# First attention: four heads in 32 rows, scores of two pairs as four row tiles, maxima added by a product with ones

**Profile.** One profiled execution on the slowest core, in us unless ns is written; L12 is line 12 of the kernel. 1 busy time (PEld: TensorE's weight loads), 2 busy tenths in 40 slices (PEclk: granted clock), 3 DMA queues, 4 the chain that ended last, 5 costly groups with the idle time before them and its releaser, 6 DMA issues.

```text
span 372.3 us, 8660 instructions; the slowest of 8 cores (367.4 to 372.3 us)
## 1 busy us (share of the span) xinstructions
PE 340.0 (91%) x3280; PEld 249.0 (67%) x3280; DVE 200.8 (54%) x445; ACT 157.1 (42%) x515; POOL 135.7 (36%) x239
## 2 busy tenths in 40 slices
PE   0579999999999999999999844999999999999995
PEld 0447667686666666766667533787977777777774
DVE  3254555556566666565665552342336566656673
ACT  0304333233324343333433412332368777776781
POOL 4253554335546456444345155311222203320200
PEclk9999999999999999999999985899999999999997
DMA  6990000000000000000000000000000000000000
GB/s 135 261 332 20 2 4 0 8 2 2 2 0 2 4 0 3 2 4 2 2 2 0 2 3 0 0 2 0 2 1 2 2 10 11 11 10 3 11 10 19
DMA packets 3609, 8.21 MB, mean 22 GB/s; under 512 B 464, under 2 KB 2768, under 8 KB 3312
## 3 DMA queue, kind: packets, MB, share of 16 engines
q1 hardware_dynamic: 3568, 7.66, 7.3%
HBM read 7.00 MB, written 0.66 MB: 21 GB/s over the span
## 4 chain that ended last, share of the span: by engine, by line
PE 89%; DMA 4%; DVE 2%; POOL 1%; issue 1%; ACT 1%; SPq 1%; POOLq 0%; ACTq 0%
PE scores L592 11%; PE scores L613 9%; PE bank L562 6%; PE scores L1352 4%; PE bank L629 4%; PE scores L1349 4%; PE bank L563 4%; DMA VEC<-in_vectors 4%; PE scores L1365 4%; PE bank L634 4%; PE bank L933 3%; PE bank L1402 3%; PE bank L603 2%; PE bank L602 2%; PE bank L648 2%; PE bank L1324 2%
## 5 line engine op out<-in xcount | busy, mean ns | idle before, releaser
L414 ACT ACTIVATE pT_a<-scores 128x1024 f32<-128x1024 f32 (+1 forms) x40 | 41.0, 1025 | 79.1 <-PE scores L613 79.1
L338 POOL TENSOR_TENSOR kB_a<-kT_a,marks_sb 128x512 f32<-128x512 f32 (+1 forms) x40 | 40.5, 1012 | 91.6 <-ACT kT_a L393 91.5
L441 DVE TENSOR_REDUCE negmax_a<-scores 128x8 f32<-128x1024 f32 (+1 forms) x40 | 47.6, 1190 | 12.1 <-PE scores L592 11.9
L592 PE MATMUL scores<-kB_a,qT_a 64*128 64x512 f32 (+1 forms) x160 | 45.3, 644 | 3.7 <-POOL kB_a L338 3.7
L1137 ACT ACTIVATE pT_a<-scores,negmax_l 128x116 f32<-128x116 f32 (+1 forms) x128 | 44.7, 355 | 7.7 <-DVE negmax_l L1203 6.6
L1203 DVE TENSOR_REDUCE negmax_l<-scores 96x2 f32<-96x256 f32 (+1 forms) x64 | 26.2, 410 | 28.4 <-PE scores L1349 15.4
L448 DVE TENSOR_TENSOR qB_a<-bank,marks_sb 128x512 f32<-128x512 f32 x40 | 27.6, 690 | 25.7 <-PE bank L603 25.7
L613 PE MATMUL scores<-qB_a,kT_a 64*128 64x512 f32 (+1 forms) x160 | 41.2, 591 | 0.0
L484 DVE RECIPROCAL rec_a<-bank 128x128 f32<-128x128 f32 (+1 forms) x24 | 23.0, 958 | 31.0 <-PE bank L634 24.8
L392 ACT ACTIVATE qT_a<-bank 128x128 f32<-128x128 f32 x40 | 11.1, 276 | 53.1 <-PE bank L563 33.1
L613 PEld LDWEIGHTS scores<-qB_a,kT_a 64*128 64x128 f32 (+1 forms) x160 | 15.0, 183 | 17.3 <-issue 17.1
(11 more groups left out here) (169 smaller groups left out, 738.5 us busy)
## 6 DMA issues: line engine op xcount, KB each, us to landing
ff_pack_sb<-in_ff_pack SPq DMA_DIRECT2D x1, 1685.0 KB, 19.1
last_pack_sb<-in_last_pack SPq DMA_DIRECT2D x1, 1360.0 KB, 21.2
self_pack_sb<-in_self_pack SPq DMA_DIRECT2D x1, 832.0 KB, 9.0
cross_pack_sb<-in_cross_pack SPq DMA_DIRECT2D x1, 832.0 KB, 15.5
VEC<-in_vectors SPq DMA_DIRECT2D x1, 640.0 KB, 14.1
out<-yt_l SPq DMA_DIRECT2D x8, 80.0 KB, 1.6
X<-in_x SPq DMA_DIRECT2D x1, 480.0 KB, 12.2
ctxT<-in_ctxT SPq DMA_DIRECT2D x1, 360.0 KB, 14.8
```

Of the source, the lines that this page charges most:

```text
L338: pool.tensor_tensor(kB[:, n % 2, :, 0:nk], kT[:, n % SLOTS, 0:nk].unsqueeze(1).broadcast_to([128, 4, nk]), mask.unsqueeze(2).broadcast_to ...
L414: act.activation(pT[0:nk, n % 4, :], S2[0:nk, :], ACT.Exp, scale=scale).then_inc(p_ready, 1)
L441: dve.tensor_reduce(negmax[:, n % 2, :, 32:36], src, AX.X, ALU.max, negate=True).then_inc(max_ready, 1)
L592: last = pe.matmul(S1[:, 512 * a:512 * a + 512].rearrange("p (m n) -> p m n", m=4)[:, :, 0:nk], qT[rows, n % SLOTS, :], kB[rows, n % 2, :, ...
```

**Old kernel.**

- median of 3 runs: 372.64 us (372.07 to 374.92)
- the profiled execution: 374.03 us
- its span on the slowest core: 372.3 us (cores: 367.4 to 372.3)
- TensorE busy: 340.0 us, 91%
- VectorE busy: 200.8 us, 54%
- ScalarE busy: 157.1 us, 42%
- GpSimd busy: 135.7 us, 36%
- granted TensorE clock, mean over cores: 0.974 to 0.979

**Computes.**

```python
h1 = _ln(x, n1_g, n1_b)
x = _attn(h1, h1, q1, k1, v1, o1_w, o1_b, heads) + x        # 128 keys
h2 = _ln(x, n2_g, n2_b)
x = _attn(h2, context, q2, k2, v2, o2_w, o2_b, heads) + x   # 120 keys
# _attn: softmax(q k^T / sqrt(8)) v, all heads, then @ wo + bo
```

**Modification.** A quad is now held in 32 rows, without rows for ones and maxima. An item's first four quads are projected at once: queries are one product of 128 columns (and its tail of 32 input rows), keys another. The fifth quads of both items are made by four column tiles of 32 (`project_tails`). So a duo has three *units* of projection instead of five pairs. Weight packs shrink accordingly.

GpSimd masks both keys and queries, a unit at a time (`place_keys`, `place_queries`).

`scores(n1, n2)` issues `S1` of pair `i + 3` and `S2` of pair `i` interleaved, each with two row tiles of 32 rows; as pairs alternate between rows 0 to 63 and 64 to 127, they are four row tiles, each with its own bank. Behind them the negated maxima are added to `S2` by a product of ones with `maxB`, in FP32R. `turn_max` turns the maxima by one transpose, and VectorE masks them into `maxB` (`place_max`, 64 partitions).

`weighted` is split into `values` and `sums`, which stand one behind the other. Every engine's order is rewritten: the tail's values move from phase 0 to phase 1, divides and residuals to other phases, `copy_hT` and `copy_v` stand ahead of the exponentials, and the pipeline starts one stage earlier. At the end, the feed-forward's first four turns all come before the last output projection, and `renormalise` stands behind them on VectorE.

```diff
-ATTENTION_PIECES = [("wq", 512), ("wk", 512), ("wv", D), ("wo", D), ("wo_tail0", D), ("wo_tail1", D)]
-SELF_TAIL_PIECES = [("wq", 512), ("wk", 512), ("wv", D)]
-CROSS_TAIL_PIECES = [("wq", 512)]
-MARK_PIECES = [("mask", 4), ("ones_rows", 1), ("ones", 128)]
+ATTENTION_PIECES = [("wq", D), ("wk", D), ("wv", D), ("wo", D), ("wo_tail0", D), ("wo_tail1", D)]
+SELF_TAIL_PIECES = [("wq", D), ("wk", D), ("wv", D)]
+CROSS_TAIL_PIECES = [("wq", D)]
+MARK_PIECES = [("mask", 4), ("max_mask", 4), ("ones", 128)]
...
+    qk, qk_tail = sb("qk", [128, 4, 2, N]), sb("qk_tail", [128, 2, 2, N])
+    kB, kB_tail = sb("kB", [128, 2, 4, N]), sb("kB_tail", [128, 4, N])
+    qB, qB_tail = sb("qB", [128, 2, 4, N]), sb("qB_tail", [128, 4, N])
+    negmax, maxB, all_ones = sb("negmax", [N, 2, 128]), sb("maxB", [128, 4, N], F32R), sb("all_ones", [128, N], F32R)
...
-    def pair_items(n):
+    def rows_of(n):
+
+        return 64 * (n % 2)
+
+    def unit_of(n):
 
         d, s = divmod(n, SLOTS)
-        return (2 * d, 2 * d + 1) if s == TAIL else (2 * d + s // 2,)
+        return 3 * d + s // 2
+
+    def last_pair(w):
+
+        d, e = divmod(w, 3)
+        return SLOTS * d + min(2 * e + 1, TAIL)
+
+    def operands(n):
+
+        d, s = divmod(n, SLOTS)
+        if s == TAIL:
+            return qk_tail[:, d % 2], kB_tail, qB_tail
+        j = 2 * d + s // 2
+        return qk[:, j % 4], kB[:, j % 2], qB[:, j % 2]
...
-        def place_blocks(n):
-
-            pool.wait_ge(qk_ready, n + 1)
-            if n >= 2:
-                pool.wait_ge(s1_done, n - 1)
-            nk = pair_keys(n)
-            pool.tensor_tensor(kB[:, n % 2, :, 0:nk], kT[:, n % SLOTS, 0:nk].unsqueeze(1).broadcast_to([128, 4, nk]),
-                               mask.unsqueeze(2).broadcast_to([128, 4, nk]), ALU.mult).then_inc(kB_ready, 1)
+        def place(w, which, to, nk, ready):
+            d, e = divmod(w, 3)
+            source = (qk_tail[:, d % 2] if e == 2 else qk[:, (2 * d + e) % 4])[:, which, 0:nk]
+            shape = [128, 4, nk]
+            pool.tensor_tensor(to[:, :, 0:nk], source.unsqueeze(1).broadcast_to(shape),
+                               mask.unsqueeze(2).broadcast_to(shape), ALU.mult).then_inc(ready, 1)
+
+        def place_keys(w):
+
+            d, e = divmod(w, 3)
+            pool.wait_ge(qk_ready, w + 1)
+            if d >= 1:
+                pool.wait_ge(s1_done, last_pair(w - 3) + 1)
+            place(w, 1, kB_tail if e == 2 else kB[:, e], keys(2 * d), kB_ready)
+
+        def place_queries(w):
+
+            d, e = divmod(w, 3)
+            pool.wait_ge(qk_ready, w + 1)
+            if d >= 1:
+                pool.wait_ge(s2_done, last_pair(w - 3) + 1)
+            place(w, 0, qB_tail if e == 2 else qB[:, e], N, qB_ready)
...
-        def order(i, d, phase):
-            at(place_blocks, i + 3, PAIRS)
-            if phase == 0:
-                at(normalise, 2 * d + 3, J)
-            elif phase == 2:
-                at(add_bias, 2 * d, J)
-                at(add_bias, 2 * d + 1, J)
-                at(reciprocal_deviation, d - 2, DUOS - 2)
-            elif phase == 4:
-                at(normalise, 2 * d + 4, J)
-            midway(i)
-
...
+        def order(i, d, phase):
+            if phase == 0:
+                at(reciprocal_deviation, d - 2, DUOS - 2)
+                at(place_keys, 3 * d + 3, 3 * DUOS)
+            elif phase == 1:
+                at(place_queries, 3 * d + 2, 3 * DUOS)
+                at(add_bias, 2 * d, J)
+            elif phase == 2:
+                at(place_queries, 3 * d + 3, 3 * DUOS)
+                at(place_keys, 3 * d + 4, 3 * DUOS)
+            elif phase == 3:
+                at(normalise, 2 * d + 4, J)
+                at(add_bias, 2 * d + 1, J)
+            else:
+                at(place_queries, 3 * d + 4, 3 * DUOS)
+                at(normalise, 2 * d + 5, J)
+                at(place_keys, 3 * d + 5, 3 * DUOS)
+            midway(i)
...
+        def copy_qk(w):
+
+            d, e = divmod(w, 3)
+            nk = keys(2 * d)
+            act.wait_ge(qk_done, w + 1)
+            if d >= 2:
+                act.wait_ge(s2_done, last_pair(w - 6) + 1)
+            if e < 2:
+                act.activation(qk[:, (2 * d + e) % 4, :, :], QK[:, 0:2 * N].rearrange("p (k n) -> p k n", k=2), ACT.Copy)\
+                   .then_inc(qk_ready, 1)
+            else:
+                r = rows_of(SLOTS * d + TAIL)
+                act.activation(qk_tail[r:r + 64, d % 2, 0, :], QK[r:r + 64, 2 * N:3 * N], ACT.Copy)
+                act.activation(qk_tail[r:r + 64, d % 2, 1, 0:nk], QK[64 - r:128 - r, 2 * N:2 * N + nk], ACT.Copy)\
+                   .then_inc(qk_ready, 1)
...
+        def place_max(n):
 
             dve.wait_ge(t_done, n + 1)
             if n >= 2:
                 dve.wait_ge(s2_done, n - 1)
-            dve.tensor_tensor(qB[:, n % 2, :, :], QM[:, 0:N].unsqueeze(1).broadcast_to([128, 4, N]),
-                              mask.unsqueeze(2).broadcast_to([128, 4, N]), ALU.mult).then_inc(qB_ready, 1)
+            rows, shape = slice(rows_of(n), rows_of(n) + 64), [64, 4, N]
+            dve.tensor_tensor(maxB[rows, :, :], MT[rows, 0:N].unsqueeze(1).broadcast_to(shape),
+                              max_mask[rows, :].unsqueeze(2).broadcast_to(shape), ALU.mult).then_inc(maxB_ready, 1)
...
         def order(i, d, phase):
-            at(place_queries, i + 1, PAIRS)
-            at(reduce_max, i + 2, PAIRS)
-            if phase == 0:
-                at(divide, 3 * d - 1, 3 * DUOS)
-            elif phase == 1:
-                for step in (statistics, aggregate):
-                    at(step, 2 * d - 4, J - 4)
-                    at(step, 2 * d - 3, J - 4)
-            elif phase == 2:
-                at(divide, 3 * d, 3 * DUOS)
-            elif phase == 3:
+            if phase == 4:
                 at(residual, 2 * d - 2, J)
                 at(residual, 2 * d - 1, J)
+            at(reduce_max, i + 3, PAIRS)
+            if phase == 0:
+                at(divide, 3 * d - 2, 3 * DUOS)
+            elif phase == 1:
+                at(divide, 3 * d - 1, 3 * DUOS)
+            elif phase == 3:
+                at(divide, 3 * d, 3 * DUOS)
+            at(place_max, i + 2, PAIRS)
+            if phase == 1:
                 at(normalise, 2 * d - 4, J - 4)
                 at(normalise, 2 * d - 3, J - 4)
-            else:
-                at(divide, 3 * d + 1, 3 * DUOS)
-
...
+            elif phase == 4:
+                for step in (statistics, aggregate):
+                    at(step, 2 * d - 2, J - 4)
+                    at(step, 2 * d - 1, J - 4)
...
+        def project_tails(d, cross, W, T):
+
+            r, nk = rows_of(SLOTS * d + TAIL), keys(2 * d)
+            quads = [(which, e, (64 - r if which == "wk" else r) + 32 * e) for which in ("wq", "wk") for e in range(2)]
+            for part in range(2):
+                for which, e, q in quads:
+                    u = (2 * d + e) % 4
+                    out = QK[q:q + 32, 2 * N:2 * N + (nk if which == "wk" else N)]
                     if cross and which == "wk":
-                        last = pe.matmul(out, W.piece("wk", C)[:, cols], M.ctxT[:, j % B, :], start=(e == ends[0]),
-                                         stop=(e == ends[1]))
+                        if part == 0:
+                            last = pe.matmul(out, W.piece("wk", C)[:, 128:160], M.ctxT[:, (2 * d + e) % B, :], start=True,
+                                             stop=True, skip_group_check=True)
                         continue
-                    pe.matmul(out, W.piece(which)[:, cols], hT[:, j % 4, 0, :], start=(e == ends[0]), stop=False)
-                    last = pe.matmul(out, T.piece(which)[:, cols], hT[:, j % 4, 1, :], start=False, stop=(e == ends[1]))
+                    last = pe.matmul(out, (W, T)[part].piece(which)[:, 128:160], hT[:, u, part, :], start=(part == 0),
+                                     stop=(part == 1), skip_group_check=True)
             last.then_inc(qk_done, 1)
...
-        def scores1(n):
-            pe.wait_ge(kB_ready, n + 1)
-            if n >= 1:
-                pe.wait_ge(max_ready, n)
-            nk = pair_keys(n)
+        def scores(n1, n2):
+
+            one, two = 0 <= n1 < PAIRS, 0 <= n2 < PAIRS
+            if one:
+                pe.wait_ge(kB_ready, unit_of(n1) + 1)
+                if n1 >= 1:
+                    pe.wait_ge(max_ready, n1)
+            if two:
+                pe.wait_ge(qB_ready, unit_of(n2) + 1)
+                pe.wait_ge(maxB_ready, n2 + 1)
+                if n2 == 0:
+                    pe.wait_ge(zeroed, 5)
+                else:
+                    pe.wait_ge(p_ready, n2)
             for a in range(2):
-                rows = slice(64 * a, 64 * a + 64)
-                last = pe.matmul(S1[:, 512 * a:512 * a + 512].rearrange("p (m n) -> p m n", m=4)[:, :, 0:nk],
```

(98 more changed lines are left out.)

237 lines of the change are left out of this document (116 added, 121 removed).

**Estimate beforehand.** TensorE was taken to bound attention. Savings of 52.6 us there, less 1.5 for GpSimd, plus 3 at the end, make 54.1 off the median of 372.64: 318.5 us, range 311 to 334.

**Effect.** Faster: a run takes 14.4% less time than it did.

The changed kernel takes 319.59 us, the median of four runs (319.0 to 320.13), against 373.43 for the kernel before beside it (372.07 to 374.92): ratio 0.8557, 95% interval 0.8517 to 0.8598. The forecast was 318.5, with a range from 311 to 334.

The account below looks back on a forecast made before the run.

Parts of the forecast that it names:

- signs of being wrong: Scores of 1.6 us or more, TensorE waiting on VectorE or GpSimd above 1 us a duo, or clock falling inside attention.
- Scores: TensorE's score products: four row tiles overlap, a pair takes 1.29 us instead of 1.92, saving 3.15 a self duo, 2.85 cross.
- Join: Two FP32 products on TensorE become one transpose, 0.54 to 0.11 us, saving 2.15 a duo.
- Projections: Query and key projections on TensorE: 5.5 to 2.3 us a self duo, 4.1 to 1.8 a cross duo.
- The waits of 0.6 and 0.8: Loss booked in attention for VectorE's lateness and the transpose's shape changes: 0.6 us a self duo, 0.8 a cross duo.
- GpSimd: Masking keys and queries takes six masks instead of five; 1.5 us booked together for duos 2 and 4.
- Start: Pipeline start: a shorter load may give 1 us, the extra S1-only stage may take 1; nothing booked.
- End: Hand-over from attention to feed-forward: third up tile 3.5 us earlier, held by GpSimd and gating; 3 booked.
- less full overlap: Rival for scores: four row tiles overlap less fully than two, a pass takes 0.56 us; 328 us, chance 0.11.
- no overlap of the two products: Rival for scores: S1 and S2 overlap only tile with tile, 0.86 us more a stage; 350 us, chance 0.05.
- tiles one by one: Rival for scores: the array takes 32-row tiles one after another, 4.1 us a stage; 420 us, chance 0.03.
- VectorE's loop: Rival in attention: VectorE's strict order becomes the loop and loses 2.1 us a duo more; 334 us, chance 0.15.

Follow-up runs that it names:

- e2: Changed kernel with the overlap of the two score products undone (S1, then the transpose of the maxima, then S2 with its ones): 392.9 us.
- e1: Changed kernel without the product of ones, so the maxima are not subtracted: 317.5 us.
- e4: Changed kernel with the product of ones in FP32 instead of FP32R: 345.7 us.
- e5: Changed kernel with place_max writing one block of 32 columns instead of four of 128, leaving out most maxima: 319.0 us.
- e10: Changed kernel with every projection of queries and keys issued twice into the same place: 332.8 us.
- e5b: Changed kernel with the light place_max (one block of 32 columns) and without the product of ones: 313.7 us.

**Why the prediction was right, and where it was not.**

The forecast missed by 1.1 us, but not every step held. None of its signs of being wrong appeared: scores take 1.30, and the clock stays full from 32.1 to 168.6, past the last scores. Three of its sums are a little off, none by more than 0.2 a duo: 3.15 less five times 0.05 is 2.9, not 2.85; the old projections give 5.5 only without their entries; and VectorE's stages add up to 14.7, not 14.9.

**Scores**: 1.29 a pair predicted, 1.30 measured, ones at 0.24 where 0.23 was taken. The overlap was tested by e2, the ones by e1 and e4.

**Join**: the step failed a little. The transpose was costed at 0.11 by two transposes that follow each other; entered from another product it takes 0.17 (82.45 to 82.62), 0.3 a duo.

**Projections**: 2.3 a self duo predicted after the change; doubling them adds 2.2. In cross 1.8 was predicted, and a unit takes 0.67 (118.22 to 118.89), the tails 0.43, 1.77 in all; doubling adds only 1.45, as 0.31 of it fills waits.

**The waits of 0.6 and 0.8** were booked for VectorE and for the transpose's changes of shape together. In self, VectorE's part is wrong. e5 took 0.5 of VectorE's work out of each stage and got back 0.02 to 0.07, and e10's added projections were paid in full. The 0.4 above 17.05 is TensorE's own: the turns' 0.3, and entries. In cross, of the 0.6 above 16.1, 0.3 is the turns' and 0.3 is waits for VectorE by e10, of which e5 gave back 0.18. The total came out right partly by luck: in self, TensorE's own shortfall stood where VectorE's waits had been booked. What I had said of VectorE's load, 87 to 91% with no cover to spare, held in another way: it is the next bound, 0.07 to 0.21 a stage behind, as e1 and e5b showed.

**GpSimd**: 1.5 was booked in duos 2 and 4 and isn't there: they take 17.49 and 16.69, their neighbours 17.44 and 16.70. No score waited for `kB` between 48 and 162 us:

```profile
PE scores L668 <- DVE negmax_a L495: 1.3, 3, 1.0
PE bank L710 <- DVE aT_tail_a L541: 0.3, 1, 0.3
```

**Start**: booked at nothing, and on the slowest cores it is nothing (30.42, 30.36), as two things cancel. The first S1 starts 2.2 earlier, at 19.00, and the further stage in front, at half clock, takes it back; in the mean of the eight cores it takes more, 1.5. What I did not see is that 4 us lay there.

**Duo 7**: 14.98 less 2.4, 12.6, predicted for its stages; 12.06 to the last scores, 0.5 better.

**End**: output projection at T + 10 predicted, T + 10.2 measured; first up tile 12.5 and 12.3; gating 18.9 and 18.5; third tile 19.7 and 19.7. Of the 3 booked 2.7 came. The fourth tile, which I had not followed, profits only by 2.3, since the clock falls a second time on the slowest core.

**Sum**: attention 51.1 predicted with the 1.5, 52.2 measured; the end 3 and 2.7. Of the **rivals**, less full overlap, no overlap of the two products and tiles one by one are excluded by the rows above. VectorE's loop did not decide here, but decides as soon as TensorE has 0.1 a stage less.
